# A wait at every sixth scatter, and 100 scatters moved from the middle stage into the prologue

**Profile.** The page is one execution under the profiler, slowest core; times in us unless marked ns, Lnnn a source line. Parts: engine busy times, 40 slices in busy tenths (PEclk is TensorE's granted clock), DMA queues, the critical chain, the costliest instruction groups (busy, mean ns, idle before and its releaser), DMA issues. The chain is left out here.

```text
span 8718.3 us, 136222 instructions
## 1 busy us (share of the span) xinstructions
PE 5021.5 (58%) x31850; PEld 4267.0 (49%) x31850; DVE 4866.6 (56%) x15713; ACT 2432.9 (28%) x7482; POOL 6134.7 (70%) x6393
## 2 busy tenths in 40 slices
PE   6667627899560015566589999834444444444443
PEld 4335426788330015555469999833334333333333
DVE  9997825667452016666668888843333333333334
ACT  0001113445120017777558888600000000000000
POOL 2777777777777777777447777477776777767776
PEclk9987869999785557777799999855555555555555
DMA  1001112222300012222389999622222222222122
GB/s 40 3 3 35 36 36 55 55 55 55 94 16 16 1 24 54 54 54 54 71 318 374 387 385 385 261 56 53 53 53 59 53 53 53 53 60 53 53 53 60
DMA packets 374158, 803.40 MB, mean 92 GB/s; under 512 B 136011, under 2 KB 179341, under 8 KB 373374
## 3 DMA queue, kind: packets, MB, share of 16 engines
q0 software_dynamic: 296832, 702.37, 26.3%
q1 hardware_dynamic: 68286, 81.82, 2.8%
q10 hardware_dynamic: 8640, 14.44, 0.6%
HBM read 731.32 MB, written 66.88 MB: 92 GB/s over the span
## 5 line engine op out<-in xcount | busy, mean ns | idle before, releaser
L2090 POOL DMA_INDIRECT edge_rows<-tab,all_slots x2352 | 2220.1, 944 | 877.9 <-issue 715.8
L2147 PE MATMUL edge_psum<-edge_rows,edge_onehot 128*128 x4992 | 1258.5, 434 | 1711.7 <-DVE edge_onehot L2117 1552.9
L2147 PEld LDWEIGHTS edge_psum<-edge_rows,edge_onehot 128*128 128x128 f32 x4992 | 1091.3, 323 | 1878.6 <-issue 1878.6
L2127 DVE TENSOR_TENSOR acc_acc<-acc_acc,edge_psum 128x128 f32 x2496 | 716.3, 287 | 1824.5 <-PE edge_psum L2147 1553.6
L185 POOL DMA_INDIRECT edge_rows<-tab,acc_pair_src x832 | 831.7, 1000 | 499.9 <-issue 216.7
L1895 PE MATMUL edge_p_m<-edge_rows,edge_onehot 128*128 128x128 f32 x9984 | 1129.0, 276 | 41.2 <-ACT edge_rows L1827 35.6
L1895 PEld LDWEIGHTS edge_p_m<-edge_rows,edge_onehot 128*128 128x128 f32 x9984 | 1120.7, 192 | 49.4 <-issue 30.2
L536 POOL DMA_INDIRECT slots_d<-all_slots,pro_row_d x782 | 763.0, 976 | 402.7 <-issue 247.5
L1827 ACT ACTIVATE edge_rows<-edge_rows,edge_coef 128x128 f32<-128x128 f32 x3328 | 995.4, 387 | 168.3 <-DMA edge_rows<-tab,acc_pair_src 168.3
L185 POOL DMA_INDIRECT edge_rows<-tab,edge_slots x832 | 798.7, 960 | 267.4 <-issue 253.2
L192 POOL DMA_INDIRECT slots_s<-acc_pays,acc_row_s x782 | 757.7, 969 | 257.6 <-issue 247.3
(11 more groups left out here) (420 smaller groups left out, 8633.6 us busy)
## 6 DMA issues: line engine op xcount, KB each, us to landing
edge_rows<-tab,all_slots POOLq DMA_INDIRECT x2352, 2.5
tab<-tab_o SPq DMA_DIRECT2D x50, 512.0 KB, 2.6
edge_rows<-tab,edge_slots POOLq DMA_INDIRECT x832, 2.6
edge_rows<-tab,acc_pair_src POOLq DMA_INDIRECT x832, 5.9
tab_src<-all_x SPq DMA_DIRECT2D x50, 260.0 KB, 2.1
all_x<-tab_src,all_slots POOLq DMA_INDIRECT x784
slots_d<-all_slots,pro_row_d POOLq DMA_INDIRECT x782
slots_s<-acc_pays,acc_row_s POOLq DMA_INDIRECT x782
```

What stands on the lines that cost most here:

```text
L2090: pool.indirect_dma_start(out=rows[:, (g % R3) * G + j, :], out_offset=None, in_=D[f"tab3_{layer}"][:, :], in_offset=bass.IndirectOffsetOn ...
L2127: v.tensor_tensor(at, at, psum[:, slot % 2, j * P:(j + 1) * P], ALU.add).then_inc(q["added"], 1)
L2147: m = pe.matmul(psum[:, slot % 2, j * P:(j + 1) * P], onehot[:, slot % 2, j, :], flat(rows[:, ds(values[j], 1), :]), start=True, stop=True)
```

**Timings so far.**

| | before |
|---|---|
| time, median of 3 runs (lowest to highest) | 8715.77 us (8708.84 to 8716.55) |
| profiled execution: time, span | 8720.25 us, 8718.3 us |
| GpSimd busy | 6134.7 us, 70% of the span |
| TensorE matmul / VectorE / ScalarE busy | 5021.5 us / 4866.6 us / 2432.9 us |
| scatters by target, 782 | busy 763.0 us, idle ahead of them 402.7 us |
| scatters by source, 782 | busy 757.7 us, idle ahead of them 257.6 us |

**Task.**

```python
edge_index = jnp.stack([src, dst])
h = jnp.maximum(_layernorm(x, axis=-1), 0.0)
x = x + _L0_gnn_ref(h, edge_index, edge_type_4, ...)    # typed messages to dst, then a GRU
h = jnp.maximum(_layernorm(x, axis=-1), 0.0)
x = x + _L1_gnn_ref(h, edge_index, ...)                 # attention: softmax over the edges of each src
h = jnp.maximum(_layernorm(x, axis=-1), 0.0)
x = x + _L2_gnn_ref(h, edge_weight1, ..., src, dst, edge_type_64)
h = jnp.maximum(_layernorm(x, axis=-1), 0.0)
x = x + _L3_gnn_ref(h, ..., edge_index)                 # three graph convolutions
```

**Change tried.**

`EARLY` and `EARLIER` are the numbers of scatters by source issued up to the end of `edges0` and up to the end of the prologue. They go from 36 and 12 to 136 and 112, so the prologue issues 112, `edges0` still 24, and `middle` 646 instead of 746. The prologue now waits for the row numbers 16 columns at a time. After each scatter whose number is 5 modulo 6, GpSimd waits until all scatters so far on that scatter's semaphore have landed.

```diff
-EARLY, EARLIER = 36, 12
+EARLY, EARLIER = 136, 112
+BURST = 6
...
 def scatter_by_source(pool, K, D, first, last):
 
     for c in range(first, last):
+        done = K["scattered"][2 + c % 2]
         pool.indirect_dma_start(out=D["slots_s"][:, :], out_offset=bass.IndirectOffsetOnAxis(ap=K["row_s"][:, c:c + 1], axis=0),
-                                in_=K["pays"][:, c, :], in_offset=None).then_inc(K["scattered"][2 + c % 2], 16)
+                                in_=K["pays"][:, c, :], in_offset=None).then_inc(done, 16)
+        if c % BURST == BURST - 1:
+            pool.wait_ge(done, 16 * (c // 2 + 1))
...
             pool.wait_ge(q["paid_s"], 1)
-            pool.wait_ge(q["rows_s"], 1)
-            scatter_by_source(pool, K, D, 0, EARLIER)
+            for c in range(0, EARLIER, COLS * BATCH):
+                pool.wait_ge(q["rows_s"], c // (COLS * BATCH) + 1)
+                scatter_by_source(pool, K, D, c, c + COLS * BATCH)
```

**Predicted.** GpSimd's rate of issuing was taken to bound the kernel where the change acts. The moved scatters' two 127 us terms cancel, and 126 waits of 1.2 us add 151 us to 8716 us: forecast 8868 us, range 8835 to 8925.

**After the run.** The kernel now needs 2.0% more time.

| | before | after |
|---|---|---|
| time, median of 8 runs (lowest to highest) | 8715.84 us (8708.84 to 8717.56) | 8884.13 us (8877.06 to 8898.89) |
| ratio to before, 95% interval | | 1.0196 (1.0185 to 1.0207) |
| profiled execution: time, span | 8720.25 us, 8718.3 us | 8893.04 us, 8891.1 us |

The kernel became slower by 168.3 us. The source view of the scatters by source after the change answers to the earlier trace rows; the first line has the shortest, middle and longest scatter in ns, the lines under it the idle time of GpSimd ahead of scatters, in us, and how often, by what ended it: a landing (`DMA`), nothing that the trace shows (`issue`), or the start of the next stage (`POOLq`).

The account below looks back on a forecast made before the run.

Parts of the forecast that it names:

- What bounds the stages: End of prologue and middle stage: GpSimd's own issuing sets the end, one scatter by source about every 1.27 us.
- The move cancels: 100 scatters leave the middle stage for the prologue: 127 us less in one, the same 127 us more in the other.
- A landing is sat out: At the paid waits on scatters: each costs 1.2 us, 126 of the 130 are paid, 151 us in all.
- guessed restart: At each paid wait: GpSimd's own restart may add some 0.3 us to about 0.95 us beyond the usual gap.
- The size, a little short: Whole kernel: 8868 us, range 8835 to 8925; chances 0.93 for slower, 0.04 for no change, 0.03 for faster.
- four waits that were to be free: Behind the gathers of the first edge stage: 4 waits cost nothing, as GpSimd sat idle for 10.28 us afterwards anyway.
- A term that was missing: Prologue and middle stage: once the two 127 us terms of the move cancel, only the waits are left.

**Why the prediction was right.**

The main cause of the 168.3 us is that GpSimd, whose rate of issuing alone sets the end of two stages, now sits idle 130 times until the scatter it has just issued has landed. In the trace those waits take 210.5 us, where 130 usual gaps of 0.31 us take 41 us: 170 us more. A wait for the scatter just issued at every sixth one, without the moved scatters, made the kernel 166.5 us slower; the moved scatters without the waits left it at a ratio of 1.0006 (0.9996 to 1.0016); twice as many waits, with the move, cost 332.9 us; and as many waits at the same places, each for the scatter before the newest, cost 30.2 us, which includes the move.

Point by point:

- **What bounds the stages.** The prediction held that GpSimd's issuing sets the end of the prologue and of the middle stage. It does: after the change GpSimd works alone for 510 us at the end of the middle stage, and 170 us of added idle time that only GpSimd has showed up in the time nearly one to one (166.5 us with the waits alone).
- **The move cancels.** It was said that 100 scatters of 1.27 us each leave one stretch whose end they set and enter another of the same kind. With the scatters moved and no waits the kernel took 8717.91 us, against 8710.70 us of the kernel before beside it, which bears that out but for the step named last below.
- **A landing is sat out.** The price was taken from another engine's wait at the end of the prologue: SyncE's load started 1.25 us after the last scatter by targets had ended, so 0.95 us beyond a usual gap, and 0.3 us was guessed for a restart. A quiet wait, as 114 of the 130 are, took 1.40 us in all, 1.10 us beyond the gap: the guess of 1.2 us was close. Nearly all of it is a landing: with the wait set on the scatter before, which had a head start of 1.26 us, 115 of the 130 waits vanished. The guessed restart of 0.3 us isn't borne out: by these rows only the 0.15 us between SyncE's 1.25 us and GpSimd's 1.40 us are left for one, and whether they are a restart isn't shown. The Trainium skill, on its page "Perfetto Trace Analysis" (DMA Instruction — SWDGE (GPSIMD)), says that the end shown for such an instruction is when the descriptors are written, not when the data has moved; the trace agrees, with GpSimd held by the landing until 1.40 us after the scatter's shown end.
- **The size, a little short.** The forecast was 8868 us (its terms add up to 8716 + 151 = 8867 us), the time 8884.13 us, inside the range of 8835 to 8925 us. The price of a wait was mis-sized: 1.2 us was put down for all, and the mean of the 130 in the trace was 1.62 - 0.31 = 1.31 us. The forecast had no long waits: a quiet one cost 1.10 us more, less than the guess, and 16 long ones, 50 us in all, raised the mean. That 1.2 us lay between the two is luck in part; with the 0.95 us read from the rows alone the sum would have been 126 x 0.95 = 120 us, 8836 us in all, at the edge of the range. Of the 16 long waits 14 fall beside other transfers: eight of the nine in the stretch where the DMA engines were 65% busy took 2.5 to 3.1 us, and the two of 5.91 and 7.04 us fell where these engines were full; VectorE was busy throughout the first of these and idle in the second. Two, of 2.47 and 3.18 us, came at a DMA share of 0.04 or less. That other transfers hold a landing up fits most of them, but no run tried it.
- **The step that failed: four waits that were to be free.** Behind the gathers of the first edge stage GpSimd's idle 10.28 us was read as slack. It is 10.28 us after the change too, and the stretch grew by 4.3 us, close to 4 x 1.10 = 4.4 us: the idle time was the step between stages, and GpSimd itself ended the stage. Before the change VectorE's last instruction there ended at 2216.12 us and GpSimd's last scatter at 2221.52 us. This step was worth 4 of the 168 us, so the forecast stood without it.
- **A term that was missing.** The move was said to leave nothing behind. GpSimd's first gather of the next stage comes 13.67 us after its last scatter instead of 6.40 us once the scatters are moved, with and without waits. In the profiled execution that is 7.3 us; with the move alone the median rose by 7.2 us, an amount whose interval includes none.

**What to carry to other kernels.**

On an engine whose issuing sets the time, price a wait for a DMA by the landing that it exposes, beyond the gap that is there anyway, times the number of waits; moving work between two stretches that the same engine bounds gains nothing. If a limit on what is in flight is wanted, wait for an older DMA than the newest: here one scatter's head start of 1.26 us took the price of 115 of 130 waits to nothing, and 9 of the 15 that were left came while a burst of other transfers was under way. Idle time behind an engine's last instruction of a stage is slack only if another engine ends the stage.

**What had not been expected.**

The step from GpSimd's last DMA of a stage to the next stage isn't fixed. After the 12 scatters in the prologue it was 6.40 us, after 112 it was 13.67 us. The trace shows the difference in the DRAIN, the instruction with which GpSimd's sequencer (the part that hands the engine its instructions) closes a stage (length in ns, then the start in us), first before, then after:

```profile
L95 POOLq DRAIN  x1: 11813/11813/11813, 1193.4 to 1193.4; - x1
```

```profile
L96 POOLq DRAIN  x1: 14272/14272/14272, 1343.2 to 1343.2; - x1
```

Before, it ended at 1193.4 + 11.8 = 1205.2 us, 1.7 us after the end of the last scatter at 1203.48; after, at 1357.5 us, 9.3 us after the end at 1348.17. The short step is the odd one: at the ends of `edges0` and `middle` the DRAIN ended 6.1 to 8.6 us after the last scatter, before and after the change, and with the waits alone, again behind 12 scatters in the prologue, 2.5 us. What sets its length wasn't tried, beyond that the long one needs no waits on scatters.

The same rows show that the sequencer is ahead of its engine: before, it had reached the DRAIN at 1193.4 us, 9 us before the last scatter began at 1202.52. A wait for the newest landing ends that lead: with the waits alone, where the 12th scatter is waited for, the sequencer reached the DRAIN at 1202.8 us, 1.4 us after that scatter's end. And yet, when the landing waited for was one scatter older, most of the waits cost nothing.

The first wait of the prologue took 3.43 us and ended by 1196.00 us; SyncE's load of `slots_d`, issued at 1186.24 us and landing after 9.0 us, was under way until 1195.2 us. With a wait at every third scatter the first gap began three scatters sooner and lasted 7.93 us, until 1197.11 us. That the load delayed the landing fits both, but wasn't tried.
